# Fill matmuls of two weight packs ahead of eleven uses of PSUM in a decoder layer

**Profiler page.** One profiled execution on the slowest core, in us unless ns is written; L12 is line 12 of the kernel. 1 busy time (PEld: TensorE's weight loads), 2 busy tenths in 40 slices (PEclk: granted clock), 3 DMA queues, 4 the chain that ended last, 5 costly groups with the idle time before them and its releaser, 6 DMA issues.

```text
span 243.0 us, 5501 instructions
## 1 busy us (share of the span) xinstructions
PE 220.1 (91%) x1744; PEld 169.3 (70%) x1744; DVE 182.0 (75%) x387; ACT 158.8 (65%) x306; POOL 99.5 (41%) x131
## 2 busy tenths in 40 slices
PE   7987678999698998999899999999999999999881
PEld 4864545675376666686488687787977889898670
DVE  6928999689999999678998669862737666746642
ACT  2468377774369458899269779498986756765530
POOL 9937686058928412333012332204312350415431
PEclk9999799999979999999999999999999999999998
DMA  6685993649852441403931422021021404000001
GB/s 186 235 246 170 186 310 135 174 133 313 282 170 65 136 142 66 132 7 96 289 90 65 134 78 73 0 81 64 3 83 56 117 16 155 24 0 22 22 24 43
DMA packets 20459, 28.08 MB, mean 116 GB/s; under 512 B 5312, under 2 KB 16192, under 8 KB 20296
## 3 DMA queue, kind: packets, MB, share of 16 engines
q1 hardware_dynamic: 19800, 26.95, 37.1%
q10 hardware_dynamic: 632, 0.79, 1.1%
HBM read 14.72 MB, written 11.27 MB: 107 GB/s over the span
## 4 chain that ended last, share of the span: by engine, by line
PE 52%; DVE 8%; issue 3%; POOL 1%; POOLq 0%; ACT 0%; DVEq 0%
PE scores L580 7%; PE scores L559 5%; PE scores L597 5%; PE bank L752 4%; PE scores L680 3%; PE scores L741 3%; PE scores L681 3%; PE bank L597 3%; DVE neg_max L1491 3%; PE scores L656 3%; PE scores L659 3%; PE bank L694 2%; PE scores L752 2%; PE bank L741 1%; DVE neg_maxx L1491 1%
## 5 line engine op out<-in xcount | busy, mean ns | idle before, releaser
L1491 DVE TENSOR_REDUCE neg_max<-scores 128x4 f32<-128x1024 f32 x64 | 75.8, 1218 | 14.7 <-PE scores L559 14.3
L1167 ACT ACTIVATE probs<-scores 128x1024 f32<-128x1024 f32 x64 | 63.9, 1025 | 10.8 <-PE scores L580 10.0
L559 PE MATMUL scores<-k_diag,q_rows 96*128 96x512 f32 x128 | 42.9, 434 | 4.8 <-DVE neg_max L1491 1.6
L580 PE MATMUL scores<-q_rows,k_diag 128*128 128x256 f32 x256 | 44.4, 302 | 1.1 <-DVE neg_max L1491 0.4
L580 PEld LDWEIGHTS scores<-q_rows,k_diag 128*128 128x128 f32 x256 | 35.4, 193 | 10.6 <-issue 6.4
L559 PEld LDWEIGHTS scores<-k_diag,q_rows 96*128 96x128 f32 x128 | 21.0, 195 | 13.5 <-issue 9.8
L1907 POOL TENSOR_SCALAR var_eps<-mean_var 128x2 f32<-128x2 f32 x24 | 5.3, 222 | 50.4 <-DVE mean_var L1521 50.3
L1491 DVE TENSOR_REDUCE neg_maxx<-scores 128x16 f32<-128x1024 f32 x16 | 19.2, 1218 | 5.1 <-PE scores L659 5.1
L1158 ACT CAST q_rows<-bank 8x128 fp32r<-8x128 f32 x54 | 13.8, 255 | 13.2 <-PE bank L568 12.4
L597 PE MATMUL bank<-probs,v_ones 128*32 128x256 f32 x320 | 19.3, 382 | 0.0
L1212 ACT ACTIVATE probsx<-scores 128x1024 f32<-128x1024 f32 x16 | 15.9, 1027 | 3.3 <-PE scores L681 3.2
(11 more groups left out here) (163 smaller groups left out, 442.3 us busy)
## 6 DMA issues: line engine op xcount, KB each, us to landing
z_self<-qk_parts SPq DMA_DIRECT2D x21, 256.0 KB, 3.9
q_rows<-z_self SPq DMA_DIRECT2D x8, 384.0 KB, 4.1
qx_slots<-z_qx SPq DMA_DIRECT2D x8, 384.0 KB, 3.4
k_diag<-z_self SPq DMA_DIRECT2D x30, 96.0 KB
z_qx<-qx_parts SPq DMA_DIRECT2D x8, 256.0 KB, 2.6
qk_swapped<-qk SPq DMA_DIRECT2D x12, 128.0 KB, 3.8
xT_sb<-x SPq DMA_DIRECT2D x1, 1024.0 KB, 6.1
z_qx<-qx_parts SPq DMA_DIRECT2D x8, 128.0 KB, 2.2
```

The lines of the kernel that those rows point to most:

```text
L559: mm = pe.matmul(score(use, b)[:, h * S:(h + 2) * S], qr_r[0:NROWS, b % 2, g, t * P:(t + 1) * P], kd_r[0:NROWS, b % 2, h:h + 2, g, :], sta ...
L580: mm = pe.matmul(score(use, b)[:, (2 * j + kt) * S:(2 * j + kt + 1) * S], kd_r[:, b % 2, 2 * half + j, g, kt * P:(kt + 1) * P], qr_r[:, b ...
L1167: ins = nc.scalar.activation(probs[:, g, 2 * half:2 * half + 2, :, :], score(use, b), ACT.Exp, scale=KSCALE)
L1491: ins = nc.vector.tensor_reduce(out, score(use, b).rearrange("p (h k) -> p h k", k=SC if g == "x" else S), AX.X, ALU.max, negate=True)
```

**Old kernel.**

- time before, median of 2 runs: 246.67 us (245.07 to 248.26)
- time of the profiled execution: 244.92 us
- its span: 243.0 us
- mean granted TensorE clock: 0.982
- PE busy: 220.1 us (91%)
- DVE busy: 182.0 us (75%)
- ACT busy: 158.8 us (65%)
- POOL busy: 99.5 us (41%)

**Computes.**

```python
x = layernorm(x + self_attention(x))           # rotary q and k, softmax over 256 keys
x = layernorm(x + cross_attention(x, ctx))     # mask * -1e9, softmax over 64 keys, dense
x = layernorm(x + relu(x @ W1 + b1) @ W2 + b2) # 128 -> 512 -> 128
```

**Patch.** A table gives a number of fills for eleven uses of PSUM, 38 in all. In `max_scores` and `max_transposes` the wait for the space's turn now comes ahead of the waits for operands, and between them `keep_busy` runs the fills: matmuls of Wq as weights with the first 256 columns of the k pack (Wk and its swapped copy) as moving data, into the space that the use is about to write. Nothing reads their results; the use's own matmuls overwrite them.

```diff
+FILL = {
+    ("M11", 0): 9, ("M00", 0): 1, ("M10", 0): 2, ("M01", 0): 2, ("M21", 0): 2, ("M30", 0): 2, ("M31", 0): 2, ("mT0",
+    0): 3, ("mT2", 0): 3, ("mT1", 1): 4, ("mT3", 2): 8,
+}
...
+            def keep_busy(space, use, b):
+
+                for _ in range(FILL.get((use, b), 0)):
+                    pe.matmul(space[:, 0:2 * D], const("wq"), wk_pack[:, 0:2 * D], start=True, stop=True)
...
             def max_scores(b, g, t):
                 use = f"M{g}{t}"
+                if TURN[use, b][1]:
+                    pe.wait_ge(*earlier(use, b))
+                keep_busy(score(use, b), use, b)
                 pe.wait_ge(q_in[b % 2], 16 * (b // 2 + 1))
                 pe.wait_ge(k_in[b % 2], 64 * (b // 2 + 1))
-                if TURN[use, b][1]:
-                    pe.wait_ge(*earlier(use, b))
                 for h in range(0, HQ, 2):
...
             def max_transposes(b, g):
+                if TURN[f"mT{g}", b][1]:
+                    pe.wait_ge(*earlier(f"mT{g}", b))
+                keep_busy(misc(f"mT{g}", b), f"mT{g}", b)
                 pe.wait_ge(max_split[g], b + 1)
                 pe.wait_ge(wv_in, 16)
-                if TURN[f"mT{g}", b][1]:
-                    pe.wait_ge(*earlier(f"mT{g}", b))
                 mm = pe.transpose(misc(f"mT{g}", b)[:, 0:P], max_parts[:, g, :, :], ident)
```

**Predicted.** The prediction took VectorE as the busier engine and fills outlasting their waits as the cost: 2.5 + 0.8 + 1.1 - 1.0 = 3.4 us, about half taken up, so 1.8 us more: 248.5 us, range 245.0 to 252.0.

**After the run.** New time over old: 1.0241, so slower.

With the change the kernel takes 249.61 us (median of 11 executions, 248.36 to 254.07). The kernel before, now with 10 executions, takes 244.52 us. The ratio is 1.0241, with a 95% interval of 1.0194 to 1.0288: the change makes the kernel 2.4% slower. Ratios here leave disturbed executions out, so they are not the quotients of the medians beside them. The executions with a trace have spans of 243.0 us before and 247.2 us after. They differ by 4.2 us, where 2.4% is about 5.9 us, so the traces show the larger part of the loss and not all of it.

What follows compares the result with a forecast made beforehand.

Steps and rivals of the forecast that it cites:

- The first nine fills outlast the wait for q and add 2.5 us at the start: Ahead of the first max scores: nine fills, 3.9 us from about 17.1, move their start from 18.50 to near 21.0.
- Single and double fills between score tiles hide behind VectorE's reductions: Between the score tiles: these fills hide behind reductions of about 1.2 us each (4.62 us for four).
- the sum: Whole kernel: 2.5 + 0.8 + 1.1 - 1.0 = 3.4 us, before about half is taken up by later idle time.
- Four fills outlast the wait at 38.54 us and add 0.8 us: Ahead of the transposes at 38.54 us: four fills of 1.7 us against 0.91 us of idle time.
- Eight fills outlast the wait at 67.24 us and add 1.1 us: Ahead of the transposes at 67.24 us: eight fills of 3.4 us against 2.30 us of idle time.
- The clock gives back 1 us: Two half-speed windows of some 2 us, worth 0.9 and 1.0 us; 1 us counted, as VectorE is nearly always busy.
- About half of the late start is taken up by later idle time: After the fills: about half of the summed 3.4 us is taken up by later idle time, leaving 1.8 us more.
- Slower by over 2%: Outcome class for the whole kernel's time, given 0.15; within 2% had 0.80 and faster by over 2% 0.05.

**Why the prediction was right in its direction and too small in its size.**

The main cause of the slower time: the thirty fills of the first 43 us last longer than the waits that they stand in, and push TensorE's fixed order back; twenty of them stand ahead of score tiles, ten ahead of three early uses for transposes of the split maxima. With the change the first score tile starts at 20.75 us instead of 18.50, and the first product of probabilities and values at 45.72 instead of 41.73; this lag of 4.0 us is still 4.2 us at the end of the span. With only those thirty fills the kernel took 252.39 us against 246.17 (ratio 1.0240, 1.0185 to 1.0295), as slow as the whole change (1.0241); with only the other eight it lost nothing that can be measured (1.0016, 0.9948 to 1.0083). Nine fills sized to end about with two waits cost nothing that can be measured (1.0004, 0.9956 to 1.0052), so it is not the fills as such.

- *The first nine fills outlast the wait for q and add 2.5 us at the start.* Right: 3.70 us for the nine, and the tile started 2.25 us later. But with these nine alone the kernel lost only 0.7 us (ratio 1.0030, 0.9990 to 1.0071).
- *Single and double fills between score tiles hide behind VectorE's reductions.* Wrong. VectorE reduces third the tile that TensorE computes fourth, and five fills stand in front of that one; VectorE waited 1.19 us for it. The end of the fourth reduction moved by 3.6 us, the start of the first by 2.3 us: 1.3 us that the sum lacked.
- *Four fills outlast the wait at 38.54 us and add 0.8 us.* Right in size: the lag on TensorE goes from 3.35 us just ahead of them (39.82 against 36.47) to 4.0 us behind them (42.58 against 38.54).
- *Eight fills outlast the wait at 67.24 us and add 1.1 us.* The overhang is there, but what it costs depends on the other fills. Alone the eight changed nothing that can be measured (1.0016). With the ten ahead of early transposes and none ahead of score tiles they seem to cost: those eighteen took 1.0108 (1.0062 to 1.0154), the ten without the eight 1.0027 (0.9984 to 1.0070), and in the trace of the eighteen the maxima were ready at 66.23 us, before the first of the eight started at 67.43, so that they held the transposes back by all of their 3.5 us. On top of the other thirty they cost nothing that can be measured (1.0241 with them, 1.0240 without), but for another reason: in the trace without them TensorE fell to half clock near 74 us and was 2.4 us behind the whole change by the sixth transposes of ctxv (150.43 against 148.07), as far as two single traces show it.
- *The clock gives back 1 us.* The granted clock rose as it had been forecast, from 0.50 to 1.00 near 69 us. Before, the stretch from those transposes to the next transposes of ctxv took 70.58 - 67.24 = 3.3 us; after, 75.01 - 72.44 = 2.6 us, so 0.7 us came back there. The low level of 0.5 is the 1.2 GHz of the two levels, and it had followed 2.3 us in which TensorE waited. The Trainium skill ("TensorE: Matmul & The Clock Gate", What's actually happening) says that the throttled state is the default and that activity releases it; this trace agrees in that the clock stayed at 1.00 where fills replaced the wait. It is no gain by itself: nine fills that kept the clock up near 69 us left the time as it was (1.0004). Nor is low clock always hidden: with the nine fills ahead of the first tile alone the clock was 0.50 from 38 to 44 us, VectorE waited 1.24 us for TensorE there, and the lag grew from 2.7 us (41.28 against 38.54) to 3.9 us (45.59 against 41.73).
- *About half of the late start is taken up by later idle time.* This is the step that failed. It came about with the nine fills alone (2.5 us late at the first tile, 0.7 us lost), but not with the change: its lag of 4.0 us at the first product of probabilities and values is 4.2 us at the end. The runs show it as costs that don't add: the twenty fills ahead of score tiles cost 0.7% (1.0020 to 1.0113), the ten ahead of early transposes 0.3% (0.9984 to 1.0070), the thirty together 2.4%. Single traces show two places where a lag shrinks, and the change has fills in both. The first lies ahead of the first transposes: with the twenty alone the lag fell there from 3.6 us (fourth tile, 24.21 against 20.65) to 2.1 us (28.39 against 26.26); with the ten in place three fills stand there, and it was still 3.5 us (29.79). From 20 to 44 us TensorE went from 18.2 to 22.9 us busy, so it had little idle time left to catch up in. But idle time alone doesn't do it: with the nine alone nothing was taken up ahead of 46 us, where the lag was 3.9 us. The second lies near 69 us, between two marks of TensorE's order, the first transposes of x1 and the second transposes of ctxv (60.57 and 70.58 us in the kernel before): that stretch took 10.0 us before, 7.2 us with the nine alone (lag from 4.7 to 1.9 us) and 7.2 us with the ten alone (70.84 less 63.61), but 9.9 us with the whole change, where the eight fills stand. These are not the whole reason, as without them it took 9.5 us. So the change lacked what takes a lag up; that its own fills use up the idle time is likely for the first place and open for the second.

The direction was right and the time of 249.6 us lies in the range of 245 to 252, but that is partly luck with the reference: 246.67 us of the kernel before came from two executions, and ten give 244.52. Measured from there, the loss is 2.4% where 0.7% was forecast. Slower by over 2% had been given 0.15, and the interval of 1.9 to 2.9% doesn't decide whether it came.

What stays open is the stretch near 69 us. With the whole change VectorE had the maxima ready at 69.4 us and the fills held the transposes to 72.44; taking these fills away should have brought some of this back and brought 0.3 us, because in that run the splits ran at 1.19 and 0.70 us instead of 0.17 and the clock fell to half behind the wait. Why the splits are quick in one arrangement and slow in another is seen in single traces only, and the early thirty may owe part of their 2.4% to it. Single traces are uncertain by over 1 us: with the last eight fills alone, none of them ahead of 66 us, the first product of probabilities and values came at 43.08 us, 1.35 us later than in the trace of the kernel before.

**What to carry to other kernels.**

A fill is sure to be free only if it ends before the operands come, so size it by the wait that is left with all other fills in place, not by the waits of the trace before: nine fills added up to 3.7 us ahead of a tile that had waited 1.2 us. Idle time of an engine with a fixed order can also be its reserve for catching up: 1.4 us of lag went ahead of the first transposes while that place was free, and 0.1 us with three fills in it. A higher mean clock (0.982 to 0.998 here) says nothing of the time until the stretch at low clock has been shown to be on the path.

**What the runs showed of the hardware.**

VectorE's splits of 128 x 8 maxima take 0.17 us when undisturbed, but 1.19 us (cast) and 1.18 us (subtraction) in the kernel before, beside a product and a difference of 1.26 us on GpSimd:

```profile
23.81 1.19 DVE L1500 CAST max_parts<-neg_max 128x8 fp32r<-128x8 f32 x1
...
23.71 1.26 POOL L1952 TENSOR_TENSOR qk_cos<-qk,rope_sb 128x512 f32<-128x512 f32 x1
```

With the change one cast took 1.64 us, ending at 29.07 us with a GpSimd memset that ended at 29.04. In all three the small instruction of VectorE ends within 0.03 us of the GpSimd instruction beside it. The Trainium skill ("SBUF — State Buffer", Who interferes with whom) says that casts in a two-port mode, and VectorE instructions with two SBUF inputs beside GpSimd instructions that read SBUF, share a port pair with GpSimd that is held for the whole instruction; these durations agree. Which splits are slow changes when TensorE's order moves by a few us: of the three ahead of the transposes near 69 us, subtractions took 1.19, 0.64 and 0.57 us before, and 0.17 us each with the nine fills ahead of the first tile.

Where the low clock lies varies from trace to trace. It was 0.57 from 26 to 28 us in the kernel before; with five fills at 22 us it was 1.00 there and 0.57 from 28 to 30 us; in the trace of the kernel with eight fills near 69 us and none earlier it was 0.50 from 22 to 24 us and from 28 to 34 us. So it isn't shown that the five fills moved it.
